# Two more tables by one-hot products, two fewer by gathers, in a recommender tower of 27 vectors

## The chip, the cores and the metric

The kernel runs on one NeuronCore of one Trainium2 chip, as one launch. The metric is the time of one execution on the device in microseconds (us). Before the change the median of three runs is 120.89 us (120.68 to 121.87).

## What is computed

For each of 512 samples, 26 rows of 128 floats are looked up, one per table, and put beside a dense vector of 128 floats. The products of all pairs of these 27 vectors (351 numbers), with the dense vector ahead and again behind, go through three layers.

```python
# ids: (512, 26); tables of 1000 rows (8 of them), 1250 (9), 12500 (8) and 125000 (1)
e = jnp.stack([tbl_0[ids[:, 0]], ..., tbl_25[ids[:, 25]]], axis=1)
combined = jnp.concatenate([dense[:, None, :], e], axis=1)           # (512, 27, 128)
interactions = jnp.einsum('bnd,bmd->bnm', combined, combined)
flat = interactions[:, triu_i, triu_j]                               # 351 pairs
h = jnp.concatenate([dense, flat, dense], axis=1)                    # (512, 607)
h = jnp.maximum(h @ W_top1 + b_top1, 0.0)                            # 512 wide
h = jnp.maximum(h @ W_top2 + b_top2, 0.0)                            # 256 wide
y = h @ W_top3                                                       # (512, 1)
```

All of it is float32; a table entry is split in a rounded part and a rest so that the one-hot products keep the precision.

## The kernel before

**Two ways to fetch rows.** Eight tables of 1000 rows are *looked up* (`LOOKED_UP`, K = 8). Such a table is loaded whole as 125 partitions of 8 chunks (`tab`, line 228), and its 512 ids are broadcast (`bid`, line 225). VectorE (DVE) makes six of the eight one-hot chunks `hot` by comparing (line 372). ScalarE (ACT) makes the other two by `away` and a Relu (lines 319 and 323), and splits off the rounded part `hi` (line 292, called by `split`). DVE makes the rest `lo` (line 375). TensorE (PE) then adds up 8 products with `hi` (line 511) and 8 with `lo` (line 515), each of 512 columns, and ACT copies the result into `fields_t` (line 329, the profile shows the helper's line 292). `hi`, `lo`, `hot` and the PSUM bank have two buffers, `tab` and `bid` three (`LOADS`).

The other 18 fields are *gathered*: GpSimd (POOL) issues 72 indirect DMAs of 128 rows each (line 253), back to back. Four gathers make a bank (18 banks). PE turns a bank by four transposes into `ps_turn` (line 439, `turn`), and one copy engine moves it to `fields_t` (`copy_turned`): DVE the even banks (line 262 in its rows), ACT the odd ones (line 292).

**Pairs.** The batch is cut in 16 units of 32 samples. `gram(u)` is 32 samples' products of 27 by 26 (line 456; a row of the profile counts two instructions per product). It waits for the copies of the banks that hold unit u. Every second gram completes a group v, and `spread_grams` takes it out of PSUM, on DVE for even v and on ACT for odd v: four `stage` copies and sixteen small `folded` copies. Group 7 is shared by both. When both groups of a tile of 128 samples are staged, eight DMAs on SP's queue (`fold`, line 213) move the staged part into `folded`; of the last tile ACT's queue issues three of the eight.

**Layers.** For a tile t, `layer1` is four quarters a t/0 to a t/3, each one product with the dense part `wd` (line 462) and three with `folded` (line 466). ACT does its Relu after the fourth (`relu1`), then `layer2` (b, line 489), DVE's `relu2`, `layer3` (c, line 496), DVE's copy of `y`. `wd` is the sum of two weight blocks, added by DVE once (line 403) at the place that `WD_AFTER` names. The last tile has its dense products made early (d3) and its own banks (lines 563 and 570).

**What sets the order.** The lookups come first on PE, with two turns between them (`EARLY_TURNS`). Everything behind them is one list, `ORDER`, read by PE, DVE and ACT alike: t is a turn, g a gram, a/b/c the layers, d the dense products. Each engine walks the list and takes its own steps strictly in that order, waiting on semaphores. So a copy of a turn can stand behind a spread on its engine.

Of the kernel before, what the change touches and what calls it, by code (L numbers as in the profile page):

```python
# [33 lines left out]
VOCAB = [1000, 1250, 1250, 125000, 12500, 1000, 1000, 1000, 1250, 12500, 1250, 12500, 12500,  # L34
         12500, 1000, 1000, 1250, 12500, 12500, 1250, 12500, 1250, 1250, 1250, 1000, 1000]
N_FIELDS = len(VOCAB)
N = N_FIELDS + 1
NJ = N - 1
LOOKUP_ROWS = 1000
LOOKED_UP = [f for f in range(N_FIELDS) if VOCAB[f] == LOOKUP_ROWS][:8]  # L40
K = len(LOOKED_UP)
GATHERED = [f for f in range(N_FIELDS) if f not in LOOKED_UP]
G = len(GATHERED)
SLOTS = [0] + [f + 1 for f in LOOKED_UP + GATHERED]
VC = 8
# [10 lines left out]
GATHERS = UNITS * G // BLOCKS  # L56
# [49 lines left out]


ORDER = """
t0 t1 t2 g0 t3 t4 g1 t5 g2 g3 t6 t7 g4 g5 t8 g6 g7 t9 t10 a0/0 a0/1 g8 t11 a0/2 a0/3 g9 t12 b0
a1/0 t13 a1/1 a1/2 g10 c0 t14 a1/3 g11 t15 b1 g12 c1 t16 g13 g14 t17 a2/0 g15 a2/1 a2/2 a2/3 d3 b2  # L110
a3/0 a3/1 a3/2 a3/3 c2
"""
STEPS = {"d": "dense", "t": "turn", "g": "gram", "a": "layer1", "b": "layer2", "c": "layer3"}

SCHEDULE = [(STEPS[x[0]], *map(int, x[1:].split("/")), 0)[:3] for x in ORDER.split()]
ACT_PARTS = 3
EARLY_TURNS = (5, 6)
WD_AFTER = 9


def tower(nc, dense_t, idx, lookup_ids, store, tables, w_dense_a, w_dense_b,
          w_folded, b1, w2, b2, w3, identity, out):
    with ExitStack() as ctx:  # L123
        def sb(name, shape, dt=F32):
            return ctx.enter_context(nc.sbuf_tensor(name, shape, dt))
# [5 lines left out]
            return ctx.enter_context(nc.semaphore(name))  # L131


        idx_parts = sb("idx_parts", [128, 2 * GATHERS + VC], I32)
        idx_sb = sb("idx_sb", [128, GATHERS], I32)
        ident = sb("ident", [128, 128])
        rows = sb("rows", [128, GATHERS, D])
# [7 lines left out]
        w3_sb = sb("w3_sb", [128, M2])  # L145
        b1_sb = sb("b1_sb", [128, M1])
        b2_sb = sb("b2_sb", [128, M2])
        row_sb = sb("row_sb", [VP, 2 * VC])
        with ExitStack() as lookups:
            def early(name, shape, dt=F32):  # L150
                return lookups.enter_context(nc.sbuf_tensor(name, shape, dt))
# [21 lines left out]
        s_tab = [sem(f"s_tab{i}") for i in range(LOADS)]  # L173
# [43 lines left out]
        @block.sync  # L217
        def _(sp):
            def lookup_loads(k):
                b = k % LOADS  # L220
                if k >= LOADS:
                    sp.wait_ge(hot_v, (VC - VC_ACT) * (k - LOADS + 1))
                    sp.wait_ge(away_ready, VC_ACT * (k - LOADS + 1))
                    sp.wait_ge(lo_ready, k - LOADS + 1)
                sp.dma_start(bid[:, b, :], lookup_ids[k:k + 1, :].broadcast_to((128, BATCH))).then_inc(s_bid[b], 16)
                src = tables[k].rearrange("(p c) d -> p c d", c=VC)
                for p0, p1 in ((0, VP // 16 * 16), (VP // 16 * 16, VP)):
                    sp.dma_start(tab[p0:p1, b], src[p0:p1]).then_inc(s_tab[b], 16)
# [61 lines left out]
        def _(act):  # L290
            def copy(dst, src):
                return nc.scalar.activation(dst, src, ACT.Copy)  # L292
# [1 line left out]

            act.wait_ge(s_idx, 16)
            for i, sign in enumerate((1.0, -1.0)):
                nc.scalar.activation(row_sb[:, i * VC:(i + 1) * VC], idx_parts[0:VP, 2 * GATHERS:], ACT.Copy,
                                     scale=sign).then_inc(row_ready, 1)

            def split(k):  # L300

                act.wait_ge(s_tab[k % LOADS], 32 * (k // LOADS + 1))
                if k >= 2:
                    act.wait_ge(looked_up, k - 1)
                halves = 2 if k == 0 else 1
# [55 lines left out]
        def _(dve):  # L361
            copy = nc.vector.tensor_copy
# [61 lines left out]
        def _(pe):  # L424
# [210 lines left out]
```

## Time and profile before

| | before |
|---|---|
| median of 3 runs | 120.89 us (120.68 to 121.87) |
| the profiled execution, its own time | 122.03 us |
| its span, first to last instruction | 120.2 us |
| PE busy | 88.4 us (74%) |
| DVE busy | 65.9 us (55%) |
| ACT busy | 66.2 us (55%) |
| POOL busy | 74.1 us (62%), 72 gathers |
| mean granted clock of PE | 0.886 |

The span is what the trace covers; 1.83 us of the execution's own time lie outside it. A row of a timeline merges neighbours of one kind: start, duration, engine, line, operation, what it writes and reads, how many, and in brackets how long the engine had been idle and what ended that. PE's rows overlap a little at their ends, so the cost of a step is best read from the start of one row to the start of the next. A granted clock of 1.00 is 2.4 GHz for PE and 0.50 is 1.2 GHz.

### The profile page before, as it was taken

The numbers are of one execution on the slowest core, as the hardware profiler recorded it, in microseconds if no ns is written. First come the engines' busy times: TensorE is split into PE (matmuls) and PEld (weight loads), VectorE is DVE, ScalarE is ACT, GpSimd is POOL, SyncE is SP. The second block draws the span as 40 slices with busy tenths as digits, with TensorE's granted clock in tenths as the row PEclk, the third lists the DMA queues.
The fourth block names the chain that finished last, engine by engine and source line by source line (L and its number), as shares of the span: only waits on it lengthen the run. The fifth ranks groups of instructions, "written<-read, shape, count | busy, mean of one in ns | idle before, by whom it ended". The sixth has DMA issues, their size and how long they took to land.

```text
span 120.2 us, 3454 instructions
## 1 busy us (share of the span) xinstructions
PE 88.4 (74%) x1432; PEld 74.7 (62%) x1432; DVE 65.9 (55%) x181; ACT 66.2 (55%) x145; POOL 74.1 (62%) x76
## 2 busy tenths in 40 slices
PE   0009999999999979386434996849528972999992
PEld 0007888666888857264333985848419761998980
DVE  0078879888988549944970302990310279370322
ACT  5069799999999656792009917003099300463111
POOL 0777878777877776777767777776777760000000
PEclk9999999999999999985555589999995897559999
DMA  2999999999999421233212322221212311011000
GB/s 63 235 232 254 247 285 248 241 238 232 256 274 398 162 71 44 72 78 71 66 44 67 83 68 56 49 64 45 64 50 69 94 46 27 0 29 30 0 0 1
DMA packets 6869, 13.98 MB, mean 116 GB/s; under 512 B 2353, under 2 KB 3037, under 8 KB 6854
## 3 DMA queue, kind: packets, MB, share of 16 engines
q1 hardware_dynamic: 4465, 8.97, 28.9%
q0 software_dynamic: 2304, 4.72, 15.5%
q8 instruction: 11, 0.18, 0.6%
q10 hardware_dynamic: 85, 0.08, 0.3%
q14 instruction: 4, 0.03, 0.1%
HBM read 13.16 MB, written 0.00 MB: 109 GB/s over the span
## 4 chain that ended last, share of the span: by engine, by line
POOL 60%; issue 19%; PE 9%; DMA 5%; ACT 2%; ACTq 1%; POOLq 1%; DVE 1%
POOL rows L253 60%; DMA rows<-store,idx_sb 3%; PE ps_gram L466 2%; PE ps_mlp L489 2%; DMA idx_parts<-idx 2%; PE ps_turn L563 1%; ACTq L213 1%; PE ps_mlp L466 1%; ACT folded L292 1%; POOLq L123 1%; PE ps_gram L456 1%; ACT stage L292 1%; PE ps_mlp L570 1%; PE ps_mlp L496 0%; PE ps_mlp L462 0%
## 5 line engine op out<-in xcount | busy, mean ns | idle before, releaser
L253 POOL DMA_INDIRECT rows<-store,idx_sb x72 | 73.9, 1026 | 24.5 <-issue 21.7
L511 PE MATMUL ps_mlp<-hot,hi 125*128 125x512 f32 x64 | 18.0, 427 | 9.3 <-ACT hi L292 8.8
L439 PE MATMUL ps_turn<-ident,rows 128*128 128x128 f32 x72 | 13.4, 314 | 14.5 <-DMA rows<-store,idx_sb 14.5
L372 DVE TENSOR_SCALAR hot<-bid,row_sb 125x512 fp32r<-125x512 int32 x48 | 19.8, 480 | 3.2 <-DMA bid<-lookup_ids 2.9
L292 ACT ACTIVATE fields_t<-ps_turn 128x64 f32<-128x64 f32 (+7 forms) x16 | 10.8, 783 | 19.5 <-PE ps_turn L439 19.4
L511 PEld LDWEIGHTS ps_mlp<-hot,hi 125*128 125x128 f32 x64 | 12.5, 205 | 13.1 <-ACT hi L292 8.8
L456 PE MATMUL ps_gram<-fields_t 128*27 128x26 f32 x1024 | 15.8, 200 | 5.6 <-DVE fields_t L262 3.5
L439 PEld LDWEIGHTS ps_turn<-ident,rows 128*128 128x128 f32 x72 | 9.0, 156 | 16.9 <-issue 13.7
L456 PEld LDWEIGHTS ps_gram<-fields_t 128*27 128x27 f32 x1024 | 12.9, 113 | 9.3 <-DVE fields_t L262 3.6
L515 PE MATMUL ps_mlp<-hot,lo 125*128 125x512 f32 x64 | 15.9, 390 | 0.0
L262 DVE COPY fields_t<-ps_turn 128x512 f32<-128x512 f32 (+7 forms) x16 | 10.5, 728 | 9.0 <-PE ps_turn L439 9.0
L286 DVE COPY folded<-ps_gram 3x48 f32<-3x48 f32 (+1 forms) x72 | 14.6, 203 | 1.1
L515 PEld LDWEIGHTS ps_mlp<-hot,lo 125*128 125x128 f32 x64 | 12.1, 189 | 2.6
L280 DVE COPY stage<-ps_gram 27x224 f32<-27x224 f32 x18 | 6.9, 384 | 11.8 <-PE ps_gram L456 11.6
L466 PE MATMUL ps_mlp<-folded,w_folded_sb 128*128 128x128 f32 x72 | 12.9, 329 | 0.0
L319 ACT ACTIVATE away<-bid,row_sb 125x512 f32<-125x512 int32 x16 | 10.6, 727 | 2.9 <-DMA bid<-lookup_ids 2.8
L375 DVE TENSOR_TENSOR lo<-tab,hi 125x1024 fp32r<-125x1024 f32 x8 | 9.9, 1233 | 3.9 <-ACT hi L292 3.9
L466 PEld LDWEIGHTS ps_mlp<-folded,w_folded_sb 128*128 128x128 f32 x72 | 12.0, 246 | 0.0
L292 ACT ACTIVATE folded<-ps_gram 3x48 f32<-3x48 f32 (+3 forms) x56 | 11.3, 201 | 0.7
L292 ACT ACTIVATE stage<-ps_gram 27x224 f32<-27x224 f32 x14 | 4.9, 348 | 11.1 <-PE ps_gram L456 10.9
L292 ACT ACTIVATE fields_t<-ps_mlp 128x512 f32<-128x512 f32 x8 | 10.0, 1247 | 1.6 <-PE ps_mlp L515 1.6
L292 ACT ACTIVATE hi<-tab 125x1024 fp32r<-125x1024 f32 (+1 forms) x9 | 8.7, 979 | 1.0 <-DMA tab<-tbl 1.0
(32 smaller groups left out, 60.9 us busy)
## 6 DMA issues: line engine op xcount, KB each, us to landing
tab<-tbl SPq DMA_DIRECT2D x8, 448.0 KB
bid<-lookup_ids SPq DMA_DIRECT2D x8, 256.0 KB, 6.7
rows<-store,idx_sb POOLq DMA_INDIRECT x72, 7.1
w_folded_sb<-w_folded SPq DMA_DIRECT2D x1, 768.0 KB, 10.3
w_sb<-w SPq DMA_DIRECT2D x1, 512.0 KB, 9.4
tab<-tbl SPq DMA_DIRECT2D x8, 52.0 KB
dense_sb<-dense_t SPq DMA_DIRECT2D x1, 256.0 KB, 10.7
wd<-w_dense_a SPq DMA_DIRECT2D x1, 256.0 KB, 7.6
```

The costliest lines, as they stand in the source:

```text
L253: pool.indirect_dma_start(out=rows[:, m, :], out_offset=None, in_=store[:, :], in_offset=bass.IndirectOffsetOnAxis(ap=idx_sb[:, m:m + 1], ...
L262: last = copy(dst, ps_turn[:, n % 2, i:i + w, :])
L286: last = copy(folded[32 * q:32 * q + rows_q, t, :, to], grams[0:rows_q, CHUNKS * q:CHUNKS * (q + 1)])
L292: return nc.scalar.activation(dst, src, ACT.Copy)
L319: nc.scalar.activation(away[:, c - c0, :], bid[0:VP, k % LOADS, :], ACT.Abs, bias=row_sb[:, VC + c:VC + c + 1]).then_inc(away_ready, 1)
L372: nc.vector.tensor_scalar(hot[:, k % 2, c, :], bid[0:VP, k % LOADS, :], row_sb[:, c:c + 1], None, ALU.is_equal).then_inc(hot_v, 1)
L375: nc.vector.tensor_tensor(lo[:, k % 2], tab[:, k % LOADS], hi[:, k % 2].bitcast(F32), ALU.subtract)\
L439: last = nc.tensor.transpose(ps_turn[:, n % 2, i:i + BLOCKS, :], rows[:, m, :], ident[:])
L456: last = nc.tensor.matmul(ps_gram[32 * g:32 * g + N, v % GRAM_BUFS, at:at + NJ], fields_t[:, b, :], fields_t[:, b, 1:N], start=True, stop= ...
L466: last = nc.tensor.matmul(o, w_folded_sb[:, c, m * 128:(m + 1) * 128], folded[:, t, c, :], start=False, stop=(c == CHUNKS - 1))
L511: nc.tensor.matmul(ps_mlp[:, k % 2, :], hi[:, k % 2, c, :], hot[:, k % 2, c, :], start=(c == 0), stop=False)
L515: last = nc.tensor.matmul(ps_mlp[:, k % 2, :], lo[:, k % 2, c, :], hot[:, k % 2, c, :], start=False, stop=(c == VC - 1))
```

## The change

Two of the nine tables of 1250 rows join the looked-up ones: K is 10, and 16 fields are gathered, by 64 indirect DMAs in 16 banks. A table of 1250 rows has 125 partitions of 10 chunks; ACT still makes two chunks of its one-hot, DVE eight. With 16 gathered fields a unit of 32 samples is exactly one bank, so each gram needs one new turn. `ORDER` is written anew for this, and the two early turns move behind lookups 7 and 8.

```diff
-LOOKED_UP = [f for f in range(N_FIELDS) if VOCAB[f] == LOOKUP_ROWS][:8]
+LOOKED_UP = ([f for f in range(N_FIELDS) if VOCAB[f] == 1000][:8]
+             + [f for f in range(N_FIELDS) if VOCAB[f] == 1250][:2])
...
-VC = 8
-VP = LOOKUP_ROWS // VC
+VP = 125
+VCS = [VOCAB[f] // VP for f in LOOKED_UP]
+VC = max(VCS)
...
+VC_DVE = [vc - VC_ACT for vc in VCS]
...
-t0 t1 t2 g0 t3 t4 g1 t5 g2 g3 t6 t7 g4 g5 t8 g6 g7 t9 t10 a0/0 a0/1 g8 t11 a0/2 a0/3 g9 t12 b0
...
+t0 t1 t2 g0 t3 g1 t4 g2 t5 g3 t6 g4 t7 g5 t8 g6 a0/0 a0/1 t9 g7 a0/2 a0/3 t10 g8 b0 t11 g9 c0 g10
...
-EARLY_TURNS = (5, 6)
+EARLY_TURNS = (7, 8)
...
-                for c in range(VC - VC_ACT):
+                for c in range(VC_DVE[k]):
...
-                for c in range(VC):
+                for c in range(VCS[k]):
```

The loads, the split in `hi` and `lo`, the waits and the row numbers follow the chunk count of each table. The rows below are the program's own order on an engine.

**DVE behind its last lookup, before.** `lo` is its last lookup step, the copies of `fields_t` from `ps_turn` are turns (a bank can be cut in two copies), `stage` and `folded` are a spread.

```order
L375 TENSOR_TENSOR lo<-tab,hi 125x1024
L395 COPY fields_t<-dense_sb 128x4x4x8 x4
L262 COPY fields_t<-ps_turn 128x16x32
L262 COPY fields_t<-ps_turn 128x4x32
L262 COPY fields_t<-ps_turn 128x12x32
L262 COPY fields_t<-ps_turn 128x8x32 x2
L280 COPY stage<-ps_gram 27x14x16 x4
L286 COPY folded<-ps_gram 3x3x16
```

The same place in the changed kernel:

```order
L382 TENSOR_TENSOR lo<-tab,hi 125x1280
L403 COPY fields_t<-dense_sb 128x4x4x8 x4
L267 COPY fields_t<-ps_turn 128x16x32 x2
L285 COPY stage<-ps_gram 27x14x16 x4
L291 COPY folded<-ps_gram 3x3x16
```

Before, the copies of banks 0, 2 and 4 stood ahead of the first spread; now those of banks 0 and 2 do, and that of bank 4 stands behind it (in the list, t4 is now behind g1).

**DVE ahead of layer 1, changed kernel.** The rows begin with the last four small copies of the spread of group 2 (grams 4 and 5).

```order
L291 COPY folded<-ps_gram 3x3x16
L291 COPY folded<-ps_gram 6x3x16
L291 COPY folded<-ps_gram 9x3x16
L291 COPY folded<-ps_gram 12x3x16
L267 COPY fields_t<-ps_turn 128x16x32
L411 TENSOR_TENSOR wd<-wd,wd_b 128x512
L267 COPY fields_t<-ps_turn 128x16x32
L391 TENSOR_SCALAR h2<-ps_mlp,b2_sb 128x128 x2
```

The sum `wd` stands behind that spread and the copy of bank 8, as it did before; what moved is PE's first layer-1 step, shown next.

**PE at its first layer-1 quarters, before.** L439 is a turn (four transposes), L456 a gram (32 products), L462 and L466 a quarter.

```order
L456 MATMUL ps_gram<-fields_t 27x26 x64
L439 MATMUL ps_turn<-ident,rows 128x128 x4
L456 MATMUL ps_gram<-fields_t 27x26 x64
L439 MATMUL ps_turn<-ident,rows 128x128 x8
L462 MATMUL ps_mlp<-dense_sb,wd 128x128
L466 MATMUL ps_mlp<-folded,w_folded_sb 128x128 x3
```

The same place in the changed kernel:

```order
L464 MATMUL ps_gram<-fields_t 27x26 x32
L447 MATMUL ps_turn<-ident,rows 128x128 x4
L464 MATMUL ps_gram<-fields_t 27x26 x32
L447 MATMUL ps_turn<-ident,rows 128x128 x4
L464 MATMUL ps_gram<-fields_t 27x26 x32
L470 MATMUL ps_mlp<-dense_sb,wd 128x128
L474 MATMUL ps_mlp<-folded,w_folded_sb 128x128 x3
```

Before, the quarter a0/0 came behind turn 10 and gram 7; now it comes behind turn 8 and gram 6, ahead of turn 9.

## Rows read from the trace of the kernel before

**Rows 1.** The chain that ended last: start, duration in us, what; last gather and behind.
```profile
97.88 3.84 DMA rows<-store,idx_sb
101.76 0.47 PE ps_turn L439
```

**Rows 2.** POOL's timeline: the first and the 24th of the 72 gathers.
```profile
3.28 1.08 POOL L253 DMA_INDIRECT rows<-store,idx_sb  x1 [2.83 <-DVE idx_sb L364]
...
37.94 0.94 POOL L253 DMA_INDIRECT rows<-store,idx_sb  x1 [0.30 <-issue]
```

**Rows 3.** PE's timeline: last lookup, turn 2 and gram 0.
```profile
38.07 2.08 PE L511 MATMUL ps_mlp<-hot,hi 125*128 125x512 f32 x8
...
41.80 0.60 PE L439 MATMUL ps_turn<-ident,rows 128*128 128x128 f32 x4
43.24 0.74 PE L456 MATMUL ps_gram<-fields_t 128*27 128x26 f32 x64 [0.83 <-ACT fields_t L292]
```

**Rows 4.** DVE's timeline: the last lookup's six compares and its `lo`.
```profile
35.01 2.51 DVE L372 TENSOR_SCALAR hot<-bid,row_sb 125x512 fp32r<-125x512 int32 x6
37.92 1.28 DVE L375 TENSOR_TENSOR lo<-tab,hi 125x1024 fp32r<-125x1024 f32 x1 [0.41 <-ACT hi L292]
```

**Rows 5.** ACT's timeline: one lookup's cycle, from copy to copy, and its `hi`.
```profile
34.62 1.27 ACT L292 ACTIVATE fields_t<-ps_mlp 128x512 f32<-128x512 f32 x1
...
36.80 1.09 ACT L292 ACTIVATE hi<-tab 125x1024 fp32r<-125x1024 f32 x1
...
38.70 1.28 ACT L292 ACTIVATE fields_t<-ps_mlp 128x512 f32<-128x512 f32 x1
```

**Rows 6.** PE's timeline at the full clock: gram 8, turn 11, quarters a0/2 and a0/3.
```profile
69.98 0.95 PE L456 MATMUL ps_gram<-fields_t 128*27 128x26 f32 x64
70.86 0.75 PE L439 MATMUL ps_turn<-ident,rows 128*128 128x128 f32 x4
71.44 0.39 PE L462 MATMUL ps_mlp<-dense_sb,wd 128*128 128x128 f32 x2
...
72.33 0.39 PE L462 MATMUL ps_mlp<-dense_sb,wd 128*128 128x128 f32 x2
...
76.08 1.95 PE L489 MATMUL ps_mlp<-h,w_sb 128*128 128x128 f32 x16
77.87 0.39 PE L462 MATMUL ps_mlp<-dense_sb,wd 128*128 128x128 f32 x2
```

**Rows 7.** DVE's timeline: the spread of group 2, the copy of turn 8, `wd`.
```profile
55.72 1.58 DVE L280 COPY stage<-ps_gram 27x224 f32<-27x224 f32 x4 [3.17 <-PE ps_gram L456]
...
60.82 1.15 DVE L262 COPY fields_t<-ps_turn 128x512 f32<-128x512 f32 x1
61.80 0.69 DVE L403 TENSOR_TENSOR wd<-wd,wd_b 128x512 f32<-128x512 f32 x1
```

**Rows 8.** ACT's timeline: a spread, the copy behind it, and a Relu of layer 1.
```profile
88.20 1.41 ACT L292 ACTIVATE stage<-ps_gram 27x224 f32<-27x224 f32 x4
...
93.06 1.17 ACT L292 ACTIVATE fields_t<-ps_turn 128x384 f32<-128x384 f32 x2
...
109.66 1.14 ACT L339 ACTIVATE h<-ps_mlp,b_sb 128x128 f32<-128x128 f32 x4 [2.25 <-PE ps_mlp L466]
```

**Rows 9.** SP's queue: the five folding DMAs of the last tile.
```profile
105.78 3.68 SPq L213 DMA_DIRECT2D folded<-stage  x5
```

**Rows 10.** PE's timeline: the last tile's quarters a3.
```profile
112.07 2.84 PE L466 MATMUL ps_gram<-folded,w_folded_sb 128*128 128x128 f32 x24
```

**Rows 11.** PE's timeline: quarters a0/0 and a0/1, and turn 15 after a wait.
```profile
66.43 0.64 PE L462 MATMUL ps_mlp<-dense_sb,wd 128*128 128x128 f32 x2
...
68.13 0.63 PE L462 MATMUL ps_mlp<-dense_sb,wd 128*128 128x128 f32 x2
...
90.47 0.97 PE L439 MATMUL ps_turn<-ident,rows 128*128 128x128 f32 x4 [2.66 <-DMA rows<-store,idx_sb]
```

**Rows 12.** Busy time by window: length, PE, PEld, DVE, ACT, POOL busy, clock, DMA share, GB/s.
```profile
62.00:72.00 10.00, 8.46 (x162) 7.71 (x162) 1.66 (x3) 5.84 (x22) 7.56 (x9) 0.59 0.26 69
```

More of the change, by code:

```diff
@@ L38 @@
 NJ = N - 1
-LOOKUP_ROWS = 1000
-LOOKED_UP = [f for f in range(N_FIELDS) if VOCAB[f] == LOOKUP_ROWS][:8]
+LOOKED_UP = ([f for f in range(N_FIELDS) if VOCAB[f] == 1000][:8]
+             + [f for f in range(N_FIELDS) if VOCAB[f] == 1250][:2])
 K = len(LOOKED_UP)
@@ L44 @@
 SLOTS = [0] + [f + 1 for f in LOOKED_UP + GATHERED]
-VC = 8
-VP = LOOKUP_ROWS // VC
+VP = 125
+VCS = [VOCAB[f] // VP for f in LOOKED_UP]
+VC = max(VCS)
 LOADS = 3
 VC_ACT = 2
+VC_DVE = [vc - VC_ACT for vc in VCS]
+KINDS = sorted(set(VCS))
+ROW_AT = [sum(KINDS[:KINDS.index(vc)]) for vc in VCS]
+ROW_COLS = sum(KINDS)
 UNIT = 32
@@ L108 @@
 ORDER = """
-t0 t1 t2 g0 t3 t4 g1 t5 g2 g3 t6 t7 g4 g5 t8 g6 g7 t9 t10 a0/0 a0/1 g8 t11 a0/2 a0/3 g9 t12 b0
-a1/0 t13 a1/1 a1/2 g10 c0 t14 a1/3 g11 t15 b1 g12 c1 t16 g13 g14 t17 a2/0 g15 a2/1 a2/2 a2/3 d3 b2
-a3/0 a3/1 a3/2 a3/3 c2
+t0 t1 t2 g0 t3 g1 t4 g2 t5 g3 t6 g4 t7 g5 t8 g6 a0/0 a0/1 t9 g7 a0/2 a0/3 t10 g8 b0 t11 g9 c0 g10
+a1/0 a1/1 t12 g11 a1/2 a1/3 t13 g12 b1 c1 a2/0 a2/1 t14 g13 a2/2 a2/3 g14 b2 t15 g15 c2 d3
+a3/0 a3/1 a3/2 a3/3
 """
@@ L131, in sem @@
             return ctx.enter_context(nc.semaphore(name))
-        idx_parts = sb("idx_parts", [128, 2 * GATHERS + VC], I32)
+        idx_parts = sb("idx_parts", [128, 2 * GATHERS + ROW_COLS], I32)
         idx_sb = sb("idx_sb", [128, GATHERS], I32)
@@ L147, in tower @@
         b2_sb = sb("b2_sb", [128, M2])
-        row_sb = sb("row_sb", [VP, 2 * VC])
+        row_sb = sb("row_sb", [VP, 2 * ROW_COLS])
         with ExitStack() as lookups:
@@ L221, in lookup_loads @@
                 if k >= LOADS:
-                    sp.wait_ge(hot_v, (VC - VC_ACT) * (k - LOADS + 1))
+                    sp.wait_ge(hot_v, sum(VC_DVE[:k - LOADS + 1]))
                     sp.wait_ge(away_ready, VC_ACT * (k - LOADS + 1))
@@ L225, in lookup_loads @@
                 sp.dma_start(bid[:, b, :], lookup_ids[k:k + 1, :].broadcast_to((128, BATCH))).then_inc(s_bid[b], 16)
-                src = tables[k].rearrange("(p c) d -> p c d", c=VC)
+                src = tables[k].rearrange("(p c) d -> p c d", c=VCS[k])
                 for p0, p1 in ((0, VP // 16 * 16), (VP // 16 * 16, VP)):
-                    sp.dma_start(tab[p0:p1, b], src[p0:p1]).then_inc(s_tab[b], 16)
+                    sp.dma_start(tab[p0:p1, b, 0:VCS[k]], src[p0:p1]).then_inc(s_tab[b], 16)
             sp.dma_start(idx_parts[:], idx).then_inc(s_idx, 16)
@@ L296, in _ @@
             for i, sign in enumerate((1.0, -1.0)):
-                nc.scalar.activation(row_sb[:, i * VC:(i + 1) * VC], idx_parts[0:VP, 2 * GATHERS:], ACT.Copy,
+                nc.scalar.activation(row_sb[:, i * ROW_COLS:(i + 1) * ROW_COLS], idx_parts[0:VP, 2 * GATHERS:], ACT.Copy,
                                      scale=sign).then_inc(row_ready, 1)
@@ L304, in split @@
                     act.wait_ge(looked_up, k - 1)
-                halves = 2 if k == 0 else 1
-                for c in range(0, VC, VC // halves):
-                    copy(hi[:, k % 2, c:c + VC // halves], tab[:, k % LOADS, c:c + VC // halves])\
+                part = VCS[k] // (2 if k == 0 else 1)
+                for c in range(0, VCS[k], part):
+                    copy(hi[:, k % 2, c:c + part], tab[:, k % LOADS, c:c + part])\
                         .then_inc(hi_ready, 1)
@@ L316, in _ @@
                         act.wait_ge(hot_a, k)
-                    c0 = VC - VC_ACT
-                    for c in range(c0, VC):
+                    c0 = VC_DVE[k]
+                    for c in range(c0, VCS[k]):
+                        at = ROW_COLS + ROW_AT[k] + c
                         nc.scalar.activation(away[:, c - c0, :], bid[0:VP, k % LOADS, :], ACT.Abs,
-                                             bias=row_sb[:, VC + c:VC + c + 1]).then_inc(away_ready, 1)
+                                             bias=row_sb[:, at:at + 1]).then_inc(away_ready, 1)
                     split(k)
                     act.wait_ge(away_ready, VC_ACT * (k + 1))
-                    nc.scalar.activation(hot[:, k % 2, c0:VC, :], away[:, 0:VC - c0, :], ACT.Relu,
+                    nc.scalar.activation(hot[:, k % 2, c0:VCS[k], :], away[:], ACT.Relu,
                                          bias=1.0, scale=-1.0).then_inc(hot_a, 1)
@@ L370, in _ @@
                     dve.wait_ge(looked_up, k - 1)
-                for c in range(VC - VC_ACT):
-                    nc.vector.tensor_scalar(hot[:, k % 2, c, :], bid[0:VP, k % LOADS, :], row_sb[:, c:c + 1], None,
+                for c in range(VC_DVE[k]):
+                    at = ROW_AT[k] + c
+                    nc.vector.tensor_scalar(hot[:, k % 2, c, :], bid[0:VP, k % LOADS, :], row_sb[:, at:at + 1], None,
                                             ALU.is_equal).then_inc(hot_v, 1)
                 dve.wait_ge(hi_ready, k + 2)
-                nc.vector.tensor_tensor(lo[:, k % 2], tab[:, k % LOADS], hi[:, k % 2].bitcast(F32), ALU.subtract)\
+                nc.vector.tensor_tensor(lo[:, k % 2, 0:VCS[k]], tab[:, k % LOADS, 0:VCS[k]],
+                                        hi[:, k % 2, 0:VCS[k]].bitcast(F32), ALU.subtract)\
                     .then_inc(lo_ready, 1)
@@ L503, in lookup @@
                 pe.wait_ge(hi_ready, k + 2 if k else 1)
-                for c in range(VC):
-                    if k == 0 and c == VC // 2:
+                for c in range(VCS[k]):
+                    if k == 0 and c == VCS[0] // 2:
                         pe.wait_ge(hi_ready, 2)
-                    if c < VC - VC_ACT:
-                        pe.wait_ge(hot_v, (VC - VC_ACT) * k + c + 1)
-                    elif c == VC - VC_ACT:
+                    if c < VC_DVE[k]:
+                        pe.wait_ge(hot_v, sum(VC_DVE[:k]) + c + 1)
+                    elif c == VC_DVE[k]:
                         pe.wait_ge(hot_a, k + 1)
@@ L513, in lookup @@
                 pe.wait_ge(lo_ready, k + 1)
-                for c in range(VC):
+                for c in range(VCS[k]):
                     last = nc.tensor.matmul(ps_mlp[:, k % 2, :], lo[:, k % 2, c, :], hot[:, k % 2, c, :],
-                                            start=False, stop=(c == VC - 1))
+                                            start=False, stop=(c == VCS[k] - 1))
                 last.then_inc(looked_up, 1)
@@ L603, in gather_order @@
         return a.reshape(UNITS, UNIT, G).transpose(0, 2, 1).reshape(GATHERS, 128).T
-    row = np.arange(128 * VC, dtype=np.int32).reshape(128, VC)
+    row = np.concatenate([np.arange(128 * vc, dtype=np.int32).reshape(128, vc) for vc in KINDS], axis=1)
     arranged = {
```

## The prediction, made before the changed kernel ran

> **What bounds the kernel now.** I read the chain of work that ended last first. It runs through all 72 gathers of GpSimd without a gap: the last one starts at 97.88, its rows have landed at 101.76, and turn 17 starts at once [rows 1]. What follows it (quarters of tile 2, the last gram, its spread and fold, the last tile's layers) takes the other 18.4 us to the span's end at 120.2. So before, the gathers set the end, and PE, DVE and ACT had slack in the middle. GpSimd's timeline gives the rate: from the 24th gather at 37.94 [rows 2] to the 72nd at 97.88 there are 48 steps, 1.249 us each. The first 23 steps, beside the lookups, take 34.66 us, 1.507 each. The change shortens this chain by lengthening the lookups, which stand ahead of everything else on PE. The question is which of the two comes later.
>
> **Gathers.** Eight fewer at 1.249 give 10.0 us. Against this stand more slow gathers. The first 23 steps cost 34.66 − 23 × 1.249 = 5.9 us extra over eight tables, 0.75 a table with six compares; for eight compares I take 1.0, so 2.0 us for the two new tables (bounds: 0, and one whole compare of 0.41 [rows 4] for each of the 16 new ones, 6.6). The last gather starts near 89.9 and its rows are there near 93.8 (89.8 to 98.4), 8 us earlier than before.
>
> Here a rule of the Trainium skill is weighed. SBUF — State Buffer, section "SBUF: two separate sides", says that a VectorE operation in a two-port mode locks GpSimd out of a shared port for the whole operation, and that GpSimd cannot write the descriptors of its DMAs meanwhile. By it the two tables would take up to the 6.6 us; by the rows, 2.0. The trace shows gathers slower beside the compares, by less than the whole lock.
>
> **Lookups.** PE's 16 products of the last lookup take 41.80 − 38.07 = 3.73 us [rows 3], so 20 take 4.66. DVE needs 8/6 of 2.5 plus 1.25 × 1.28, 4.9 us [rows 4]; ACT's cycle of 4.08 grows by a quarter of `hi`'s 1.09 to 4.35 [rows 5]. PE with a turn of 0.4 between the tables (5.1 us a table) covers both, so nothing new ends later than PE. Lookup 7 ends at 41.8 as before, and with t0, lookup 8, t1, lookup 9 turn 2 starts at 41.8 + 0.4 + 4.7 + 0.4 + 4.7 = 51.9 or so, 10.1 us later. Gram 0 follows 1.4 us behind, as before [rows 3], at 53.3.
>
> **The catch-up.** Now PE has the rows of nine banks waiting, and DVE and ACT set the pace. Steps, start to start at the full clock: gram 0.9, turn 0.55 (0.58 there), quarter 0.9, layer 2 1.8 [rows 6]; layer 3 0.5 by my estimate, for two products of the same width as a quarter's four. A spread holds DVE for 60.82 − 55.72 = 5.1 us [rows 7] and ACT for 4.9 [rows 8]; a copy takes 1.17. DVE takes its steps in the list's order. Gram 1 ends at 55.75; the spread of group 0 runs to 60.85; only then comes the copy of bank 4, to 62.0. Turn 6 wants its PSUM buffer and gram 4 its data, so PE, done with gram 3 at 58.55, idles for 3.5 us. Then t6, g4, t7, g5 run to 64.9, the spread of group 2 to 70.1, the copy of bank 8 to 71.3, and `wd` (0.7 [rows 7]) to 72.0. Quarter a0/0 needs `wd` and is now next after gram 6, which ended at 66.4: **5.6 us idle**. Before, `wd` was ready at 62.5 [rows 7], four us ahead of its use at 66.43 [rows 11], because PE waited for turn 10's gathers anyway; that cover is gone.
>
> **From 72.0 on.** To the end of gram 15, PE has 7 turns (3.9), 9 grams (8.1), 12 quarters (10.9), three of layer 2 (5.4) and two of layer 3 (0.9): 29.2 us. Its waits, by the same bookkeeping: b0 stands behind ACT's Relu, which stands behind the spread of group 3 (starts 75.7, Relu from 80.5, PE there at 78.6): 2.3 us. b1 likewise behind the spread of group 5: 2.1. c1 waits 0.8 for DVE's Relu, a2/0 1.1 for the fold of tile 2 (eight DMAs at 0.74 [rows 9] and about 1.5 to land), gram 15 waits 1.3 for the copy of the turn right ahead of it. Together 7.6, so gram 15 ends at 108.8, and turn 15 starts at 106.1: its rows have lain there since 93.8. The gathers are off the path by 12 us.
>
> **The tail.** Behind gram 15 come c2 and d3, covered by the last spread and fold. Staged after 0.8, folded by five DMAs in 3.7 [rows 9] and landed 1.5 later, with small waits 6.3 us: a3 starts at 115.2. From a3 to the end it was 120.2 − 112.07 = 8.1 us [rows 10], less 0.5 because c2 now lies ahead: 7.6. The span is then 122.8 us with PE at the full clock throughout. The same bookkeeping done on the old list with its landing times puts a3 at 111.5, where the trace has 112.07.
>
> **The clock.** In this trace, PE's granted clock was at 0.50 (1.2 GHz) for much of 62 to 72, mean 0.59 [rows 12], after the engine had waited for DVE and gathers; quarter a0/0 took 68.13 − 66.43 = 1.7 us there, against 0.9 [rows 11, 6]. Turn 15 restarted after 2.66 us of idle time and its four transposes took 0.97 us, against 0.60 for those of turn 2, which came out of steady work [rows 11, 3]. Before, most of this lay in slack. Now PE is on the path, and the idle stretches of 3.5 and 5.6 us are both followed by work that sets the end. I price each at two quarters' worth, 1.6 us: together 3.2. A fall ahead of a3 or b0 (idle 5 and 2.3 us) would cost as much again each; none at all would cost nothing. Forecast: a span of 126.0.
>
> The profiled execution took 122.03, 1.83 more than its span and 1.14 more than the median. Carrying the difference of spans (+5.8) to the median: 120.9 + 5.8 = **126.7 us**.
>
> **The rivals.**
>
> - *The clock stays up* (0.22). PE is idle less in sum than before, and the falls don't come or fall where DVE sets the pace: span 122.8, time 123.5. Against it: turn 15 ran slowly after 2.66 us of idle time [rows 11], and the new waits are longer. TensorE: Matmul & The Clock Gate, Part 1, says that the gate goes by how busy the array has been recently, which speaks for this rival between the waits and against it after the long ones.
> - *More falls* (0.12). With b0 and a3 after waits as well, four falls, 6.4 us: span 129.2, time 129.9.
> - *Faster: the gathers still set the end* (0.12). The mechanism is that PE has reached turn 15 by the time its rows land, 93.8. Then the end is 93.8 plus the 18.4 behind turn 17, less 1.3 for a2/0 and 0.5 for layer 3, which no longer lie behind it: span 110.4, time 111.1. It takes a PE that arrives 12 us sooner than I reckon; even with none of the 7.6 us of waits behind 72.0 the span would be 115.2 and the time 115.9, and this nearer case is what most of the chance is for. For it speaks that the old list's waits inside the middle were mostly for gathers.
> - *No difference* (0.13). The gathers' gain and the lookups' 10 us cancel: half of the waits behind 72.0 absent and one fall, span 120.6, time 121.3.
> - The forecast, two falls or their worth, holds 0.41.
>
> **How the numbers follow.** About 1% is what a measurement of this kernel can tell from no change. Slower by over 1% (above 122.1) are the forecast, the clock that stays up and the many falls, 0.75 together. Within 1% lies the cancelling case, 0.13; faster is the rival of the gathers, 0.12. The range leaves out the faster case and the far end of the many falls: 119.9 to 130.8. The forecast's own range is 124.5 to 128.5.
>
> **What would show it.** Right: turn 2 near 51.9, the last gather's start near 90, turn 6 after an idle stretch put down to DVE's copy, a0/0 near 72 or later after one put down to `wd`, turn 15 without any wait for its gather, a chain of waits with DVE and ACT spreads in place of GpSimd's gathers. Wrong: a PE that waits for gathers in the last third, or a lookup stage that ends before 50 because PE was not its pace.

## The result and the profile after

The changed kernel takes 132.05 us (median of four runs, 130.59 to 137.01) where the kernel before took 121.38 beside it (120.68 to 122.02). The ratio is **1.0738, 95% interval 1.0608 to 1.0869**: 7% slower. The forecast was slower by 4.8% (126.7 us, 119.9 to 130.8). Some executions of any kernel here run some per cent longer than its others, and the ratio leaves them out: it rests on executions of 130.59 and 130.07 us of the changed kernel, while the profiled one took 137.01. Its lengths are therefore above the ratio, so a trace of 128.2 us with the same list, of a run described below, is put beside it where the account of the forecast rests on lengths.

The page of the changed kernel: span and busy times, then the chain that ended last by engine and by line.

```profile
span 135.2 us, 3535 instructions
...
PE 100.2 (74%) x1464; PEld 83.8 (62%) x1464; DVE 74.4 (55%) x191; ACT 74.1 (55%) x147; POOL 69.2 (51%) x68
...
PEclk9999999999999999999757757976998699985569
...
PE 63%; DVE 11%; ACT 10%; DMA 6%; issue 5%; SPq 3%
```

The chain has turned over. Before, GpSimd's gathers were 60% of it; now GpSimd isn't on it and PE is, with spreads and copies of DVE and ACT between. GpSimd's last gather starts where it was forecast (89.9), and far ahead of its use:

```profile
90.39 0.94 POOL L258 DMA_INDIRECT rows<-store,idx_sb  x1 [0.30 <-issue]
```

PE's timeline of the changed kernel, where the lookups end and where it waits (start, duration, what, and in brackets the idle time ahead and what ended it):

```profile
46.05 2.56 PE L519 MATMUL ps_mlp<-hot,hi 125*128 125x512 f32 x10 [1.41 <-issue]
...
56.06 0.60 PE L447 MATMUL ps_turn<-ident,rows 128*128 128x128 f32 x4
57.50 0.74 PE L464 MATMUL ps_gram<-fields_t 128*27 128x26 f32 x64 [0.83 <-ACT fields_t L297]
...
66.14 1.12 PE L447 MATMUL ps_turn<-ident,rows 128*128 128x128 f32 x4 [2.94 <-DVE fields_t L267]
...
78.13 0.76 PE L470 MATMUL ps_mlp<-dense_sb,wd 128*128 128x128 f32 x2 [5.38 <-DVE wd L411]
...
89.19 3.19 PE L497 MATMUL ps_mlp<-h,w_sb 128*128 128x128 f32 x16 [2.16 <-ACT h L345]
...
103.43 3.65 PE L497 MATMUL ps_mlp<-h,w_sb 128*128 128x128 f32 x16 [2.16 <-ACT h L345]
...
115.93 0.60 PE L447 MATMUL ps_turn<-ident,rows 128*128 128x128 f32 x4
117.78 0.71 PE L464 MATMUL ps_gram<-fields_t 128*27 128x26 f32 x62 [1.25 <-ACT fields_t L297]
...
124.81 5.46 PE L474 MATMUL ps_gram<-folded,w_folded_sb 128*128 128x128 f32 x24 [1.60 <-DMA folded<-stage]
```

Turn 2 comes at 56.06, where it was at 41.80 [rows 3]. Turn 6 waits 2.94 us for DVE's copy of bank 4, a0/0 waits 5.38 us for `wd`, both b0 and b1 wait 2.16 us for ACT's Relu. Turn 15 has no bracket: it waits for no gather. The last tile's quarters take 5.46 us, where they took 2.84 [rows 10]. The windows show at what clock (length, busy of PE, PEld, DVE, ACT, POOL, granted clock, DMA share, GB/s):

```profile
64.00:66.00 2.00, 0.00 (x0) 0.00 (x0) 1.91 (x6) 1.91 (x8) 1.70 (x2) 1.00 0.26 66
66.00:70.00 4.00, 3.69 (x88) 2.76 (x92) 1.25 (x2) 2.38 (x13) 2.97 (x4) 0.50 0.35 84
...
78.00:82.00 4.00, 3.87 (x18) 3.90 (x19) 0.03 (x1) 0.00 (x0) 3.08 (x4) 0.50 0.20 49
...
126.00:130.00 4.00, 4.00 (x20) 4.00 (x20) 0.70 (x2) 0.37 (x1) 0.00 (x0) 0.50 0.00 0
```

Behind the waits ahead of turn 6, a0/0 and a3, PE's granted clock is 0.50, which is 1.2 GHz; the windows that hold b0 and b1 are mixed (0.59 and 0.69). Before, PE had low clock between 62 and 72 too [rows 12], but it still came early to its next turn and waited for gathers:

```profile
75.62 0.63 PE L439 MATMUL ps_turn<-ident,rows 128*128 128x128 f32 x4 [1.56 <-DMA rows<-store,idx_sb]
```

### The profile page after: what moved, and what is told of

Same layout as the page of the kernel before. It is cut to its first block, busy times and chain, and to the rows that moved or that the text cites. A ratio compares the mean times of both kernels' runs of the same rounds, so it can differ in the third digit from the quotient of the medians.

```text
span 135.2 us, 3535 instructions
## 1 busy us (share of the span) xinstructions
PE 100.2 (74%) x1464; PEld 83.8 (62%) x1464; DVE 74.4 (55%) x191; ACT 74.1 (55%) x147; POOL 69.2 (51%) x68
## 4 chain that ended last, share of the span: by engine, by line
PE 63%; DVE 11%; ACT 10%; DMA 6%; issue 5%; SPq 3%
PE ps_mlp L519 17%; PE ps_mlp L523 15%; PE ps_mlp L497 7%; PE ps_gram L464 6%; PE ps_turn L447 5%; PE ps_mlp L474 5%; DVE folded L291 5%; ACT folded L297 5%; DMA tab<-tbl 5%; PE ps_gram L474 4%; DVE stage L285 3%; ACT fields_t L297 3%; PE ps_mlp L470 2%; SPq L218 2%; ACT stage L297 2%
## 5 line engine op out<-in xcount | busy, mean ns | idle before, releaser
L258 POOL DMA_INDIRECT rows<-store,idx_sb x64 | 69.0, 1078 | 21.9 <-issue 19.2
L519 PE MATMUL ps_mlp<-hot,hi 125*128 125x512 f32 x84 | 23.3, 423 | 12.3 <-ACT hi L297 9.0
L379 DVE TENSOR_SCALAR hot<-bid,row_sb 125x512 fp32r<-125x512 int32 x64 | 26.5, 484 | 4.4 <-DMA bid<-lookup_ids 3.1
L297 ACT ACTIVATE fields_t<-ps_turn 128x512 f32<-128x512 f32 x8 | 9.6, 1203 | 22.2 <-PE ps_turn L447 22.2
L523 PE MATMUL ps_mlp<-hot,lo 125*128 125x512 f32 x84 | 21.7, 404 | 0.0
L267 DVE COPY fields_t<-ps_turn 128x512 f32<-128x512 f32 x8 | 9.3, 1164 | 13.7 <-PE ps_turn L447 13.6
L382 DVE TENSOR_TENSOR lo<-tab,hi 125x1024 fp32r<-125x1024 f32 (+1 forms) x10 | 12.8, 1280 | 6.9 <-ACT hi L297 6.9
L297 ACT ACTIVATE hi<-tab 125x1024 fp32r<-125x1024 f32 (+2 forms) x11 | 11.1, 1018 | 4.3 <-DMA tab<-tbl 4.2
L497 PE MATMUL ps_mlp<-h,w_sb 128*128 128x128 f32 x48 | 8.9, 361 | 4.3 <-ACT h L345 4.3
L497 PEld LDWEIGHTS ps_mlp<-h,w_sb 128*128 128x128 f32 x48 | 8.2, 263 | 4.8 <-issue 4.7
```

Source lines behind the costliest of these rows:

```text
L258: pool.indirect_dma_start(out=rows[:, m, :], out_offset=None, in_=store[:, :], in_offset=bass.IndirectOffsetOnAxis(ap=idx_sb[:, m:m + 1], ...
L382: nc.vector.tensor_tensor(lo[:, k % 2, 0:VCS[k]], tab[:, k % LOADS, 0:VCS[k]], hi[:, k % 2, 0:VCS[k]].bitcast(F32), ALU.subtract)\
L497: last = nc.tensor.matmul(ps_mlp[:, 1, n * TILE:(n + 1) * TILE], w2_sb[:, m, n * 128:(n + 1) * 128], h1[:, t % 2, m, :], start=(m == 0), s ...
```

## The experiments

Each ran beside the kernel before on the same chip, in three groups (before: 120.17, 120.17 and 120.85 us). My theory had two rivals. Mine: the change lost its time *behind* the lookups, by steps that stand in list order on DVE and ACT, and by low clock after the waits. The first rival: the 10 us and more of extra lookups set the end and no list makes them up. The second rival: the gathers still set it.

### Are the gathers off the path?

Eight repeated gathers, into a tile that nobody reads, behind the lookups; the same edit in both kernels.

```diff
...
             for m in range(GATHERS):
+                for i in range(8 if m == 44 else 0):
+                    pool.indirect_dma_start(out=spare[:, i, :], out_offset=None, in_=store[:, :],
+                                            in_offset=bass.IndirectOffsetOnAxis(ap=idx_sb[:, i:i + 1], axis=0))\
+                        .then_inc(s_spare, 16)
```

> The changed kernel with eight more gathers (repeats of the first eight, into a tile that nobody reads) between gathers 44 and 45, behind the lookups, so the last gather starts about 10 us later, near 100. My theory: the gathers are off the path by over 10 us, change under 1 us. Rival, that the gathers still set the end: 10 us slower, 140 us.

> The kernel before with the same eight repeated gathers between gathers 44 and 45. Both theories of the change expect the end to follow the gathers here: eight steps of 1.249 us, 10 us slower, 130 us. It tells what the same edit costs where the gathers do set the end. No change would mean that the reading of the kernel before was wrong.

The kernel before: 129.67 us, ratio 1.0773 (1.0671 to 1.0874), 9.5 us slower for eight steps of 1.249. The changed kernel: 131.35 us, ratio 1.0881 (1.0801 to 1.096), where the changed kernel alone has 1.0738 and, run again, 1.0834 (1.0749 to 1.0919). That is at most 1.4%, within the intervals, where the same edit cost the kernel before 8%. The trace of the changed kernel with them: GpSimd's last gather, and PE's turn 15.

```profile
101.21 0.94 POOL L264 DMA_INDIRECT rows<-store,idx_sb  x1 [0.30 <-issue]
```

```profile
110.86 0.60 PE L453 MATMUL ps_turn<-ident,rows 128*128 128x128 f32 x4
```

The last gather is 10.8 us later and turn 15 still doesn't wait for it. The second rival is out.

### The two waits of the catch-up

First the number that places the sum `wd` on DVE, alone:

```diff
-WD_AFTER = 9
+WD_AFTER = 7
```

> The changed kernel with one number changed: DVE adds the two dense weight blocks (wd) right after the copy of turn 6, ahead of the spread of group 2, instead of behind it. My theory (PE waits for steps queued in list order on DVE and ACT): the 5.4 us wait ahead of a0/0 shrinks to under 1.5 us and, with the low clock behind it gone too, the kernel gains 3.5 to 8 us, to 122 to 127 us. Rival (the lookups' 10 to 14 us alone set the end): no change, 130 us. Rival (gathers set the end): no change.

124.0 us (121.83 to 125.5) beside 120.17: 3% over the kernel before by the medians, for which no interval is on record, where the changed kernel's medians are 9% apart. This one number gives back more than half of the loss. DVE's timeline: `wd` now stands ahead of the spread of group 2.

```profile
64.80 0.68 DVE L411 TENSOR_TENSOR wd<-wd,wd_b 128x512 f32<-128x512 f32 x1
68.46 1.58 DVE L285 COPY stage<-ps_gram 27x224 f32<-27x224 f32 x4 [2.98 <-remote]
```

And PE's first quarter of layer 1, with no wait ahead of it:

```profile
70.19 0.46 PE L470 MATMUL ps_mlp<-dense_sb,wd 128*128 128x128 f32 x2
```

It starts 7.9 us earlier than in the first trace of the changed kernel. Of these, 3.7 are a lookup stage that ended sooner in this execution (gram 0 at 53.84, not 57.50); from gram 0 to a0/0 it is 16.4 us, not 20.6.

Then turn 4 ahead of gram 1, so that its copy stands ahead of the first spread:

```diff
-t0 t1 t2 g0 t3 g1 t4 g2 t5 g3
+t0 t1 t2 g0 t3 t4 g1 g2 t5 g3
```

> The changed kernel with turn 4 moved ahead of gram 1 in the list, so that DVE copies bank 4 ahead of the spread of group 0. My theory: the 2.9 us wait ahead of turn 6 goes, but DVE's spread of group 2 and wd come only little earlier, so 1 to 4 us are gained, 126 to 129 us. If the lookups' length or the gathers set the end: no change, 130 us.

128.43 us, ratio 1.066 (1.0567 to 1.0753). Turn 6's wait is gone, but a0/0 still waits for `wd`:

```profile
71.37 0.76 PE L470 MATMUL ps_mlp<-dense_sb,wd 128*128 128x128 f32 x2 [5.11 <-DVE wd L411]
```

The wait for bank 4's copy is worth little by itself: `wd`, further down the same engine's list, is late all the same.

### Another list for the same work

The list was drawn up by the bookkeeping of the prediction, as a small program that walks it: durations from rows, each engine in list order. Only the list and `WD_AFTER` differ from the changed kernel.

```diff
-t0 t1 t2 g0 t3 g1 t4 g2 t5 g3 t6 g4 t7 g5 t8 g6 a0/0 a0/1 t9 g7 a0/2 a0/3 t10 g8 b0 t11 g9 c0 g10
-a1/0 a1/1 t12 g11 a1/2 a1/3 t13 g12 b1 c1 a2/0 a2/1 t14 g13 a2/2 a2/3 g14 b2 t15 g15 c2 d3
-a3/0 a3/1 a3/2 a3/3
+t0 t1 t2 g0 t3 t4 g1 g2 t5 g3 t6 t7 t8 g4 g5 t9 g6 a0/0 g7 t10 g8 t11 a0/1 g9 a0/2 g10 a0/3 t12 g11
+b0 a1/0 a1/1 g12 c0 t13 a1/2 t14 g13 a1/3 b1 t15 g14 g15 a2/0 a2/1 c1 a2/2 a2/3 d3 b2
+a3/0 a3/1 a3/2 a3/3 c2
...
-WD_AFTER = 9
+WD_AFTER = 6
```

> The changed kernel (ten looked up, 16 gathered) with another list: layer 1 begins only behind gram 6 and is thinly spread, turns run two to four ahead of grams, layers 2 and 3 come long after the Relu they wait for, wd is added at t6. Nothing else differs. My theory, that the changed kernel lost by the order behind its lookups and not by its lookups: PE meets the last gathers as they land, span about 110.5 to 114, time 112 to 117 us, faster than the kernel before. Rival, that 10 to 14 us more of lookups can't be made up: 125 to 130 us.

> e3_list again with more rounds, for its interval against the kernel before: 0.97 to 0.98 of it, 116.7 to 118 us.

117.29 us, ratio 0.9761 (0.9677 to 0.9845), and in the run with more rounds 116.49 us, **ratio 0.9621 (0.9545 to 0.9697)**. With the same ten lookups and 16 gathers the changed kernel is now *faster* than the kernel before, by 2.4 to 3.8%, which rules out the first rival. The trace of the second run, PE's timeline:

```profile
56.23 0.77 PE L464 MATMUL ps_gram<-fields_t 128*27 128x26 f32 x64 [0.83 <-ACT fields_t L297]
...
65.37 0.66 PE L447 MATMUL ps_turn<-ident,rows 128*128 128x128 f32 x4 [2.22 <-DVE fields_t L267]
...
72.31 0.46 PE L470 MATMUL ps_mlp<-dense_sb,wd 128*128 128x128 f32 x2 [0.91 <-DMA folded<-stage]
...
93.93 2.06 PE L497 MATMUL ps_mlp<-h,w_sb 128*128 128x128 f32 x16 [0.55 <-ACT h L345]
95.83 0.60 PE L447 MATMUL ps_turn<-ident,rows 128*128 128x128 f32 x4
...
105.60 2.84 PE L474 MATMUL ps_gram<-folded,w_folded_sb 128*128 128x128 f32 x24
```

and its clock by window:

```profile
66.00:76.00 10.00, 8.09 (x343) 6.64 (x343) 7.14 (x22) 5.22 (x14) 7.56 (x9) 1.00 0.24 62
...
96.00:106.00 10.00, 9.28 (x196) 8.54 (x195) 5.06 (x22) 4.64 (x15) 0.00 (x0) 1.00 0.08 18
```

From gram 0 to the end it is 57.6 us. In the profiled execution of the changed kernel it was 77.7, and in the trace of 128.2 us with the old list 74.5. The longest waits for other work are 2.22, 0.91 and 0.55 us, and the clock is 1.00 in this execution. Turn 15 comes at 95.83, close behind the gathers (the last starts at 90.67), and the list has both tile 2's quarters and layer 2 to fill the time of the last spread and fold.

Two things vary between executions of this list. The trace of its first run (span 116.0) has low clock between 64 and 70 us, and there turn 11 waits for its gathers, so that the chain that ended last runs through GpSimd again up to that point:

```profile
POOL 48%; PE 29%; issue 14%; DMA 5%; ACT 1%; DVE 1%
...
77.01 1.09 PE L447 MATMUL ps_turn<-ident,rows 128*128 128x128 f32 x4 [2.12 <-DMA rows<-store,idx_sb]
```

In the second run's trace PE is 72% of the chain and GpSimd isn't on it. With this list the two chains are nearly level.

A second list tells whether that was luck in one place (the edit is shown against the first list):

```diff
-t0 t1 t2 g0 t3 t4 g1 g2 t5 g3 t6 t7 t8 g4 g5 t9 g6 a0/0 g7 t10 g8 t11 a0/1 g9 a0/2 g10 a0/3 t12 g11
-b0 a1/0 a1/1 g12 c0 t13 a1/2 t14 g13 a1/3 b1 t15 g14 g15 a2/0 a2/1 c1 a2/2 a2/3 d3 b2
+t0 t1 t2 g0 t3 t4 g1 g2 t5 g3 t6 g4 t7 t8 t9 g5 t10 g6 a0/0 g7 a0/1 g8 a0/2 a0/3 g9 b0 t11 g10 t12 a1/0
+t13 a1/1 g11 a1/2 a1/3 g12 c0 t14 g13 b1 t15 g14 g15 a2/0 a2/1 a2/2 c1 a2/3 d3 b2
...
-WD_AFTER = 6
+WD_AFTER = 8
```

> The changed kernel with a second list that the bookkeeping puts level with that of e3_list (gram 5 behind turn 9, wd at t8, b0 behind gram 9). Same theory: 115 to 118 us, faster than before. If e3_list owed its time to luck in one place, this one is at 120 us or more.

115.88 us, ratio 0.9624 (0.9564 to 0.9684), the same gain as the first list's. So it wasn't luck in one place.

Does any newly drawn list gain as much on the kernel before?

```diff
...
+t0 t1 g0 t2 t3 t4 t5 g1 t6 g2 g3 t7 t8 a0/0 g4 a0/1 g5 g6 t9 t10 g7 t11 a0/2 g8 a0/3 t12 g9 g10 a1/0
+a1/1 t13 b0 g11 a1/2 t14 g12 a1/3 c0 t15 b1 g13 t16 a2/0 a2/1 a2/2 a2/3 g14 t17 g15 c1 d3 b2
+a3/0 a3/1 a3/2 a3/3 c2
...
-WD_AFTER = 9
+WD_AFTER = 8
```

> The kernel before (eight looked up, 18 gathered) with a list drawn up by the same bookkeeping as that of e3_list: wd added at t8, gram 15 directly behind turn 17, layer 1 spread out. Theory: this kernel is held by its gathers, so a better list gains only what lies behind the last one, 0 to 2.5 us, 118 to 120 us. Rival (the 3 us gained by e3_list come from any good list and not from the eight fewer gathers): 116 to 117.5 us, as e3_list.

123.87 us, ratio 1.023 (1.011 to 1.035): slower, where a gain of 0 to 2.5 us was expected. PE's timeline shows a0/0 waiting for a fold, and the last turn late:

```profile
60.81 0.76 PE L462 MATMUL ps_mlp<-dense_sb,wd 128*128 128x128 f32 x2 [4.64 <-DMA folded<-stage]
...
102.57 0.86 PE L456 MATMUL ps_gram<-fields_t 128*27 128x26 f32 x64 [2.24 <-issue]
103.36 1.11 PE L439 MATMUL ps_turn<-ident,rows 128*128 128x128 f32 x4
105.72 0.96 PE L456 MATMUL ps_gram<-fields_t 128*27 128x26 f32 x64 [1.25 <-ACT fields_t L292]
```

Turn 17 stands behind gram 14 and starts at 103.36, 1.6 us later than in the old list [rows 1], and its four transposes take 1.11 us at low clock, though the last gather starts at 97.69, no later than before. The bookkeeping expected 118 to 120 us and was 3 to 5% off here, which is as much as the gain that was looked for. This list gives the kernel before nothing. That no list could give it anything wasn't shown, so how much of the 2.4 to 3.8% is due to the eight fewer gathers, and how much to care with the list, stays open.

### What the low clock costs

Products of the identity matrix, into columns of PSUM that are free then, at the places where PE waits. Ahead of b1 and a3 the filling first waits until an earlier `y` is copied, because it writes to the same bank; nothing else in the list or its waits changes. A row of the profile counts two instructions per product.

```diff
+            def fill(n):
+                for i in range(n):
+                    nc.tensor.matmul(ps_mlp[:, 1, 384:512], ident[:], ident[:], start=True, stop=True)
...
+                if step == "turn" and n == 6:
+                    fill(12)
+                if step == "layer1" and (n, m) == (0, 0):
+                    fill(22)
+                if step == "layer2" and n < 2:
+                    if n:
+                        pe.wait_ge(y_ready, n)
+                    fill(8)
+                if step == "layer1" and (n, m) == (3, 0):
+                    pe.wait_ge(y_ready, 3)
+                    fill(12)
```

> The changed kernel with idle-time products of the identity into unused columns of PSUM, at the places where PE waits: 12 ahead of turn 6, 22 ahead of a0/0, 8 ahead of b0 and of b1, 12 ahead of a3. They add work and change no wait for another engine. If low clock after the waits costs what my forecast says (1.6 us a fall, two to four falls), the granted clock stays near 1.00 and the kernel gains 3 to 7 us, 123 to 127 us. If the clock is harmless: no change or 1 to 3 us slower, 130 to 133 us.

128.44 us, ratio 1.0632 (1.0534 to 1.073), against 1.0738 and 1.0834 without: 1 to 2% gained by the ratios, though the intervals touch, and less than the 3 to 7 us expected. The trace (L435 is the filling):

```profile
85.72 1.95 PE L501 MATMUL ps_mlp<-h,w_sb 128*128 128x128 f32 x16
...
117.14 4.61 PE L435 MATMUL ps_mlp<-ident 128*128 128x128 f32 x24
121.59 2.84 PE L478 MATMUL ps_gram<-folded,w_folded_sb 128*128 128x128 f32 x24
```

b0 takes 1.95 us and a3 2.84, where they took 3.19 and 5.46, and the mean clock is 0.974 instead of 0.886. But the last filling starts at low clock, takes 4.61 us and runs past the landing of the fold. a3 starts 6.3 us behind the dense products ahead of it, where it started 3.7 behind them, so what a3 gains in clock is lost to its later start. From gram 0 to the end it is 73.5 us, against 77.7 in the profiled execution and 74.5 in the trace of 128.2. So this trial bounds the cost of the low clock from below only; what a shorter filling ahead of a3 would give wasn't tried.

The same ahead of turns 8 and 11 of the better list:

```diff
+                if step == "turn" and n in (8, 11):
+                    fill(8)
```

> e3_list with eight idle-time products ahead of turns 8 and 11, where its trace shows PE idle for 2.6 and 2.1 us with low clock from 63 to 72 us and after 77. If low clock there still costs time: 1 to 2 us gained, 115.5 to 116.5 us. If the gathers or DVE now set the pace behind these places: no change, 117.3 us.

115.66 us, ratio 0.9597 (0.9538 to 0.9657), against 0.9621 without. No difference that can be told: in a list without long waits, filling gains nothing.

### The loads of the larger tables

```diff
-LOADS = 3
+LOADS = 4
```

> The changed kernel with four load buffers for tables and ids in place of three, so that each load is issued one lookup earlier. If the waits of ACT for table loads (4.2 us in the profile of the changed kernel, 1.4 and 1.0 of it at the two larger tables) come from late issue: gone, 1.5 to 3 us gained, 127 to 129 us. If the DMA engines are simply full through the lookups (share 1.05 in the windows): under 0.5 us gained.

131.53 us (129.93 to 133.37), nothing gained. In the profiled execution of the changed kernel PE waited 1.41 us ahead of the first larger lookup, and here 0.26. But with three buffers, in the run with `wd` moved, that wait isn't there at all, and gram 0 starts as early:

```profile
42.68 2.52 PE L519 MATMUL ps_mlp<-hot,hi 125*128 125x512 f32 x10 [0.26 <-issue]
...
53.73 0.87 PE L464 MATMUL ps_gram<-fields_t 128*27 128x26 f32 x64 [0.83 <-ACT fields_t L297]
```

```profile
42.77 2.55 PE L519 MATMUL ps_mlp<-hot,hi 125*128 125x512 f32 x10
...
53.84 0.90 PE L464 MATMUL ps_gram<-fields_t 128*27 128x26 f32 x64 [0.83 <-ACT fields_t L297]
```

In that run ACT waits 1.1 us in all for table loads, and not for those of the larger tables, against 4.2 us in the profiled execution of the changed kernel. So the loads hold up the lookups in some executions and not in others, whatever the number of buffers, and what makes the difference isn't shown. The engines of the DMA are full through this stage (share 1.05 and 1.06 in the windows of the changed kernel between 20 and 28 us); whether that is the reason wasn't separated.

The trace of this run is the one of 128.2 us. It has the changed kernel's list, and its other steps behind the lookups are those of the changed kernel. PE's waits and the work behind them:

```profile
62.52 1.11 PE L447 MATMUL ps_turn<-ident,rows 128*128 128x128 f32 x4 [3.42 <-DVE fields_t L267]
...
74.27 0.77 PE L470 MATMUL ps_mlp<-dense_sb,wd 128*128 128x128 f32 x2 [5.29 <-DVE wd L411]
...
84.93 3.56 PE L497 MATMUL ps_mlp<-h,w_sb 128*128 128x128 f32 x16 [2.19 <-ACT h L345]
...
99.40 2.06 PE L497 MATMUL ps_mlp<-h,w_sb 128*128 128x128 f32 x16 [2.08 <-ACT h L345]
...
119.15 4.42 PE L474 MATMUL ps_gram<-folded,w_folded_sb 128*128 128x128 f32 x24 [1.56 <-DMA folded<-stage]
```

### The changed kernel once more

> The changed kernel itself, once more, to stand beside the others of this call and to give a second trace of it: 129 to 132 us, and between its runs the difference is the clock behind the waits. Turn 2 near 52 to 53 us in most runs rather than at 56 as in the first trace.

131.09 us, ratio 1.0834 (1.0749 to 1.0919). Its trace has gram 0 at 54.90, the same four waits, and again 5.46 us for a3.

## Why the prediction was right, and where it was short

The sign, the mechanism and the places were as forecast. The size was short: 1.048 against 1.0738, 2.6 percentage points. Carried to the 120.9 us that the forecast started from, the ratio gives 129.8 us, inside the range that ends at 130.8; the median of all four executions, 132.05, is above it. The table sets the forecast at the full clock beside the first trace and beside the trace of 128.2 us:

| stretch | reckoned | profiled execution | trace of 128.2 us |
|---|---|---|---|
| to turn 2 | 51.9 | 56.1 | 52.3 |
| turn 2 to a0/0 | 20.1 | 22.1 | 22.0 |
| a0/0 to turn 15 | 34.1 | 37.8 | 36.0 |
| turn 15 to a3 | 9.1 | 8.9 | 8.8 |
| a3 to the end | 7.6 | 10.4 | 9.1 |
| span | 122.8 | 135.2 | 128.2 |

- **What bounds it.** The step from gathers to PE, DVE and ACT held: the last gather started at 90.39 (89.9 reckoned), and repeated gathers cost the kernel before 9.5 us and the changed one hardly any.
- **The waits.** 3.5 us ahead of turn 6 became 2.94, 5.6 ahead of a0/0 5.38, 2.3 and 2.1 ahead of b0 and b1 2.16 each, 0.8 ahead of c1 0.70, 1.3 ahead of gram 15 1.25; a2/0's 1.1 was not there, and why it wasn't is not shown. That DVE's order was the cause of the largest is shown by moving `wd`.
- **The step that failed: the count of the falls of the clock.** I took two falls at 1.6 us, 3.2 together, behind the waits ahead of turn 6 and a0/0. In the trace of 128.2 us there are four. The turns and grams behind turn 6's wait (two of each, 62.52 to 66.70) cost 1.3 us more than reckoned, a0/0, a0/1 and turn 9 1.8, b0 1.6 and a3 1.6, while b1 ran at the full clock (2.06): 6.4 us in all, four falls at the price I had put on one. In the profiled execution there are five. a3 costs 2.6 us more than before, b0 and b1 1.2 and 1.7 more than the 1.95 of the row, the turns and grams from 66.14 to 70.75 1.7, and a0/0, a0/1 and turn 9 (78.13 to 82.66) 2.2: 9.4 us. So the rival of more falls (129.9 us, which I gave 0.12) is what came, beside executions of 130.07 and 130.59 us. The prediction named b0 and a3 as places where the clock could fall and left them out of the sum without a reason from the rows. A fall ahead of a3 can also cost more than two quarters' worth, since all its work, 12 products, may run at the low clock.
- **The lookups, a term mis-sized by little.** Turn 2 was put at 51.9. The ten traces after the first have it at 51.80 to 54.79, six of them under 52.8; the 56.06 of the first is the latest. There ACT waited 4.2 us for table loads, 1.4 and 1.0 of it at the two larger ones, where in the run with `wd` moved it waited 1.1 (turn 2 at 52.41). My reckoning of DVE's and ACT's cycles left out the loads. That costs an execution 0 to 4 us.
- **A bound that was added up wrongly.** With no extra slow gathers the last rows would land at 101.76 − 10.0 = 91.8 us, not 89.8. No other number of the forecast uses it.
- **Overlooked:** the dense products of the last tile wait for the last spread (2.26 us idle ahead of them). It cost nothing here, as a3 waits for the fold behind them.
- **GpSimd beside the compares.** The 24th gather to the last took 90.39 − 37.21 = 53.2 us for 40 steps, 3.2 us over 40 × 1.249, where 2.0 were taken from the rows. By the rule of the Trainium skill (SBUF — State Buffer, "SBUF: two separate sides"), that a VectorE operation in a two-port mode locks GpSimd out of the shared port for its whole length, it could be up to 6.6. The measured 3.2, which takes in the tail of the eighth table too, lies between, and none of these values would have moved the end.
- **The faster rival** was wrong for this list. With other lists the same work is faster than before, at 115.9 to 117.3 us, which is near the 115.9 that the rival had for a chain without the waits behind 72.0; they got there by removing waits ahead of 72.0 too.

## What to carry to other kernels

Shortening the longest chain is worth only what the next one leaves. Moving work to the front of an engine turns waiting work into a backlog, and there the consumers' order decides: look for what stands *behind* a long step on a strictly ordered engine (a 5 us spread ahead of a 0.7 us sum that everything waits for). Before discarding such a change as slower, walk its order with durations from rows: the same change was 7% slower with one list and 2 to 4% faster with others. The bookkeeping is a guide and not a measurement, as the list for the kernel before showed, which came out 2% slower. And when PE is on the path, allow for a fall of its clock behind every wait: here four or five of the five waits of 1.6 to 5.4 us were followed by one, at 1.2 to 2.6 us each.

## What the runs showed of the hardware

- At a granted clock of 0.50 (1.2 GHz) the 12 products of a3 took 5.46 us against 2.84 at 1.00, and the 8 of layer 2 3.65 against 1.95: float32 products of 128 columns follow the clock nearly in full (1.92 and 1.87 times as long).
- Behind an idle wait of 2.1 to 2.2 us PE ran b0 and b1 in 3.19 and 3.65 us in one trace; in another b0 took 3.56 and b1, behind 2.08 us of idle time, 2.06. Waits of this length are followed by low clock at some times and not at others.
- Runs of tiny products (32 of 27 by 26, 64 instructions) took 0.74 us in some places and 0.97 and more in others at a clock of 1.00, with idle gaps of 0.3 to 1.4 us that the profile puts down to no releaser, in nearly every trace. What holds them up was not tried.
- The mean clock alone doesn't give the time: 0.886 belongs to a span of 120.2 before and to one of 135.2 after. What counts is whether the slow stretch is on the path.
